# Layer 1 of a two-layer attention and expert kernel: where the expert sums and the remainder run inside a step

**Profiler page.** One profiled execution on the slowest core, in us unless ns is written; L12 is line 12 of the kernel. 1 busy time (PEld: TensorE's weight loads), 2 busy tenths in 40 slices (PEclk: granted clock), 3 DMA queues, 4 the chain that ended last, 5 costly groups with the idle time before them and its releaser, 6 DMA issues. The chain is left out here.

```text
span 2225.7 us, 45380 instructions
## 1 busy us (share of the span) xinstructions
PE 1734.4 (78%) x12879; PEld 1130.4 (51%) x12879; DVE 1488.4 (67%) x4525; ACT 1315.4 (59%) x3396; POOL 989.8 (44%) x1114
## 2 busy tenths in 40 slices
PE   4999998999955999999991677777777777856551
PEld 2555555555534789888880333334344334544441
DVE  5888888888852455555333778988888888953331
ACT  1776776676632566666652677777677777741120
POOL 4266666666661000000007654555555544138883
PEclk9999999999977999999995889999999999978896
DMA  5678877777627966666654767676566565448856
GB/s 143 159 209 226 218 194 201 195 197 194 182 91 226 320 193 200 199 199 200 197 170 134 178 156 188 177 178 163 145 166 161 152 161 143 101 117 195 189 99 111
DMA packets 413089, 390.99 MB, mean 176 GB/s; under 512 B 46640, under 2 KB 385072, under 8 KB 412848
## 3 DMA queue, kind: packets, MB, share of 16 engines
q1 hardware_dynamic: 341888, 259.97, 44.3%
q0 software_dynamic: 37904, 90.22, 16.2%
q10 hardware_dynamic: 33056, 37.90, 5.8%
HBM read 233.74 MB, written 170.16 MB: 181 GB/s over the span
## 5 line engine op out<-in xcount | busy, mean ns | idle before, releaser
L832 ACT ACTIVATE prob<-psE 128x512 f32<-128x512 f32 x1024 | 604.9, 599 | 326.1 <-PE psE L1405 272.5
L1024 DVE TENSOR_REDUCE mx<-psS 128x2 f32<-128x512 f32 x1024 | 686.0, 676 | 151.4 <-PE psS L1394 112.2
L712 POOL DMA_INDIRECT yg<-y_d,posb x256 | 272.4, 1064 | 700.7 <-DVE posb L1066 486.8
L1394 PE MATMUL psS<-k,q 128*128 128x512 bf16 x1024 | 401.2, 394 | 100.8 <-DVE mx L1024 76.7
L1405 PE MATMUL psE<-q,k 128*128 128x256 bf16 x2048 | 401.4, 279 | 24.8 <-ACT prob L832 20.3
L1510 PE MATMUL psE<-wt,xgT 128*128 (+1 forms) x1536 | 327.0, 337 | 1.1 <-ACT xgT L924 0.9
L1346 DVE TENSOR_TENSOR hid<-sil,psE 128x96 f32<-128x96 f32 x384 | 97.5, 254 | 337.1 <-ACT sil L929 311.8
L700 POOL DMA_INDIRECT xs_d<-xr,posi x256 | 251.3, 982 | 126.5 <-ACT prob L832 77.4
L1405 PEld LDWEIGHTS psE<-q,k 128*128 128x128 bf16 x2048 | 187.3, 99 | 208.5 <-ACT prob L832 66.3
L1421 PE MATMUL psO<-prob,v 128*32 128x256 f32 x4096 | 289.4, 402 | 1.0 <-ACT osb L813 1.0
L924 ACT COPY xgT<-psS 128x256 f32<-128x256 f32 x384 | 144.5, 376 | 204.9 <-PE psS L1504 146.0
(11 more groups left out here) (218 smaller groups left out, 2713.7 us busy)
## 6 DMA issues: line engine op xcount, KB each, us to landing
xg<-xs_d SPq DMA_DIRECT2D x320, 128.0 KB, 2.7
y_d<-y_all SPq DMA_DIRECT2D x320, 128.0 KB, 2.4
q<-q_stack_d SPq DMA_DIRECT2D x128, 256.0 KB
k<-k_stack_d SPq DMA_DIRECT2D x128, 256.0 KB
wt<-in_gu ACTq DMA_DIRECT2D x128, 192.0 KB
q_stack_d<-parts SPq DMA_DIRECT2D x64, 192.0 KB
k_stack_d<-parts SPq DMA_DIRECT2D x64, 192.0 KB
wt<-in_dn ACTq DMA_DIRECT2D x128, 96.0 KB
```

The costliest lines, as they stand in the source:

```text
L712: g.indirect_dma_start(yg[:, k, :], None, y0_d[:, :], bass.IndirectOffsetOnAxis(posb[b][:, k:k + 1], 0)).then_inc(d_yg, 16)
L832: a.activation(prob[gr][:, u % 4, :], psE[ring][:, :], ACT.Exp, scale=SCALE).then_inc(s_exp, 1)
L1024: v_.tensor_reduce(mx[b][:, bg // 4, :].rearrange("p (h r) -> p h r", h=2)[:, :, (bg % 4) * 2 + tt], psS[(UNITS * (st.s0 - LAG["smax"]) + ...
L1394: m_.matmul(psS[(UNITS * (st.s0 - LAG["smax"]) + u) % 3][:, :], q2[b][:, bg, tt * P:(tt + 1) * P], k2[b][:, bg, :], start=True, stop=True) ...
```

**Starting point.**

| | before |
|---|---|
| time, median of 3 runs | 2234.99 us (2228.71 to 2237.74) |
| the profiled execution's own time | 2227.42 us |
| its span | 2225.7 us |
| TensorE (PE) busy | 1734.4 us, 78% |
| VectorE (DVE) busy | 1488.4 us, 67% |
| ScalarE (ACT) busy | 1315.4 us, 59% |
| GpSimd (POOL) busy | 989.8 us, 44% |

**Computes.**

```python
x = x + _L0_xattn_ref(_layernorm(x), ctx_2048, ...)   # cross attention, 8 heads of 8 channels, 256 x 256 scores
x = x + _L0_ffn_ref(_layernorm(x), ...)               # 64 experts, the best 8 of each token, weighted
x = x + _L1_xattn_ref(_layernorm(x), ctx_2048, ...)
x = x + _L1_ffn_ref(_layernorm(x), ...)
...
# x, ctx_2048: (64, 64, 256); so 4096 tokens of 256 values
# the part that is in question, in _L0_ffn_ref:
comb = jnp.sum(jax.nn.one_hot(top_idx, E, dtype=x.dtype) * top_w[..., None], axis=1)
...
hmid = hmid * comb.T[:, :, None]
out = jnp.einsum('eti,eih->th', hmid, W_down)
```

**Patch.** In layer 1 ScalarE makes seven of the eight products, from unit 0 on; the eighth becomes one VectorE operation at unit 5, which also adds the residual `xin`. VectorE's remaining three sums stand at units 9 to 11 (four sums at 10 to 13 before). GpSimd's remainder and third part still come behind the eight gathers, but the remainder now also waits for `x2`; in the fill and the drain (steps without the stage attn) both come ahead of the gathers. The gathers are paced a little earlier, and take their row numbers from `row_all` without a copy. Some small operations move to other units.

```diff
-PACE = ((0, 2, 4, 6, 8, 10, 12, 14), (1, 2, 3, 5, 6, 7, 9, 10))
-COMB = 1
-SUM = 10
+PACE = ((0, 2, 4, 6, 8, 10, 12, 14), (1, 2, 3, 4, 5, 6, 7, 9))
+COMB = 0
+SUM = 9
...
 # GpSimd, gather
-                    if k == 0:
-                        hold(pool, s_posb, st.n1("load"))
-                    if st.s0 > LAG["load"]:
-                        hold(pool, s_comb, st.n1("load", K, k + 1 - K))
+                    if k < K - 1:
+                        wait(pool, s_comb, st.n1("load", K - 1, k + 2 - K))
+                    else:
+                        wait(pool, s_sum, st.n1("load", 1, 0))
                     paced(unit)
                     g.indirect_dma_start(yg[:, k, :], None, y0_d[:, :],
-                                         bass.IndirectOffsetOnAxis(posb[b][:, k:k + 1], 0)).then_inc(d_yg, 16)
+                                         bass.IndirectOffsetOnAxis(row_all[:, row(st.pair("load") * K + k, 1)], 0)).then_inc(d_yg, 16)
...
+                def remainder():
+                    if not st.on("front"):
+                        return
                     b = st.buf("front")
                     if L == 0:
                         hold(pool, s_qk, st.n("front"))
+                    else:
+                        hold(pool, s_qr, st.n("front"))
+                        if st.on("comb") and st.on("attn"):
+                            pool.wait_ge(s_x2, st.n1("comb"))
                     hold(pool, s_p1, st.n("front"))
-                    if L == 1:
-                        hold(pool, s_qr, st.n("front"))
                     hold(pool, s_p3, last(st, "front"))
                     g.tensor_tensor(rem[:, :, :], qk[b][:, :, :], parts[b][:, :, 0, :], ALU.subtract).then_inc(s_rem, 1)
...
+                elif st.on("attn"):
+                    for k in range(K):
+                        gather(k, PACE[L][k])
+                    remainder()
+                    third_part()
+                else:
+                    remainder()
+                    third_part()
+                    for k in range(K):
+                        gather(k, PACE[L][k])
...
 # ScalarE
-                    if L == 1 and COMB <= u < COMB + K and st.on("comb"):
+                    if L == 1 and COMB <= u < COMB + K - 1 and st.on("comb"):
...
-                    if L == 1 and u == 3 and st.on("post"):
+                    if L == 1 and u == 10 and st.on("post"):
                         act.wait_ge(s_eq, st.n1("post"))
                         a.mul(hote[:, 1, :, :], hote[:, 0, :, :], part1[:, 0:1]).then_inc(s_hote, 1)
...
-                    if u == 6 and st.on("route"):
+                    if u == (6, 8)[L] and st.on("route"):
...
 # VectorE
-                    if u == 0 and L == 1 and st.on("load"):
-                        hold(dve, d_yg, st.n1("load", 16 * K, 0) - 32 * K)
-                        v_.tensor_copy(posb[st.buf("load")][:, :], row_all[:, row(st.pair("load"), K)])\
-                          .then_inc(s_posb, 1)
...
-                    if u == 9 and st.on("place") and L == 1:
+                    if u == 12 and st.on("place") and L == 1:
...
-                    if u == 10 and st.on("place") and L == 1:
+                    if u == 13 and st.on("place") and L == 1:
...
+                    if L == 1 and u == 5 and st.on("comb"):
+                        b, t = st.buf("comb"), st.pair("comb")
+                        dve.wait_ge(d_yg, st.n1("comb", 16 * K))
+                        dve.wait_ge(d_x[b], st.nbuf("comb"))
+                        wait(dve, s_x2, st.n1("comb", 1, 0))
+                        v_.scalar_tensor_tensor(ys[:, K - 1, :], yg[:, K - 1, :], w_all[:, t * K + K - 1:t * K + K],
+                                                xin[b][:, :], ALU.mult, ALU.add).then_inc(s_sum, 1)
...
                     if L == 1 and u == SUM + 2 and st.on("comb"):
                         b = st.buf("comb")
                         ch.join("two")
-                        dve.wait_ge(d_x[b], st.nbuf("comb"))
-                        ch.add(v_.tensor_tensor(ys[:, 0, :], ys[:, 0, :], xin[b][:, :], ALU.add), "one")
-                    if L == 1 and u == SUM + 3 and st.on("comb"):
-                        b = st.buf("comb")
-                        ch.join("one")
                         wait(dve, d_x2[b], st.nbuf1("comb") - 16)
                         v_.tensor_tensor(x2[b][:, :], ys[:, 0, :], ys[:, 1, :], ALU.add).then_inc(s_x2, 1)
...
-                    if u == 9 and st.on("place"):
+                    if u == (8, 12)[L] and st.on("place"):
...
-                        ch.add(v_.tensor_scalar(tok0[:, :], tok0[:, :], float(P), None, ALU.add))
...
-                    if u == 13 - 2 * L and st.on("back"):
+                    if u == 13 - L and st.on("back"):
...
-                    if u == (9, 14)[L] and st.on("comb"):
+                    if u == (9, 12)[L] and st.on("comb"):
```

More of the change, by code:

```diff
@@ L202, in build @@
         id_acc = sb("id_acc", [P, E])
-        tok0 = sb("tok0", [P, 1])
         power = sb("power", [P, 2])
@@ L291, in build @@
         hote = ab("hote", [P, 2, K, E], BF16)
-        posb = [ab(f"posb{b}", [P, K], I32) for b in range(NB)]
         yg = ab("yg", [P, K, T])
@@ L357, in build @@
         s_eq, s_hote = sem("s_eq"), sem("s_hote")
-        s_posb, s_match = sem("s_posb"), sem("s_match")
+        s_sum, s_match = sem("s_sum"), sem("s_match")
         s_chain = sem("s_chain")
@@ L699, in scatter @@
                         paced(unit)
-                    g.indirect_dma_start(xs_d[:, :], bass.IndirectOffsetOnAxis(posi[b][:, k:k + 1], 0),
+                    g.indirect_dma_start(xs_d[:, :], bass.IndirectOffsetOnAxis(row_all[:, row(st.pair("post") * K + k, 1)], 0),
                                          xr[b][:, 0:T], None).then_inc(d_sent[b], 16)
@@ L705, in gather @@
                         return
-                    b = st.buf("load")
-                    if k == 0:
-                        hold(pool, s_posb, st.n1("load"))
-                    if st.s0 > LAG["load"]:
-                        hold(pool, s_comb, st.n1("load", K, k + 1 - K))
+                    if k < K - 1:
+                        wait(pool, s_comb, st.n1("load", K - 1, k + 2 - K))
+                    else:
+                        wait(pool, s_sum, st.n1("load", 1, 0))
                     paced(unit)
                     g.indirect_dma_start(yg[:, k, :], None, y0_d[:, :],
-                                         bass.IndirectOffsetOnAxis(posb[b][:, k:k + 1], 0)).then_inc(d_yg, 16)
-                def moved(k, unit):
-                    (scatter, gather)[L](k, unit)
+                                         bass.IndirectOffsetOnAxis(row_all[:, row(st.pair("load") * K + k, 1)], 0)).then_inc(d_yg, 16)
                 if st.on("front") or st.on("route"):
@@ L730, in body, with rotated @@
                     g.tensor_tensor(rstd[:, 1, :], below[:, :], rstd[:, 0, :], ALU.mult).then_inc(s_rstd, 1)
[L731 to L736, removed]
+                def rotated():
+                    if L == 0 and st.on("front"):
+                        b = st.buf("front")
                         hold(pool, s_qr, st.n("front"))
@@ L739, in body @@
                         g.tensor_tensor(qk[b][:, :, :], rope[:, 0, :, :], rope[:, 1, :, :], ALU.add).then_inc(s_qk, 1)
-                for k in (4, 5) if L == 0 else (4, 5, 6, 7):
-                    moved(k, PACE[L][k])
-                if st.on("front"):
+                def remainder():
+                    if not st.on("front"):
+                        return
                     b = st.buf("front")
@@ L745, in body, with third_part @@
                         hold(pool, s_qk, st.n("front"))
+                    else:
+                        hold(pool, s_qr, st.n("front"))
+                        if st.on("comb") and st.on("attn"):
+                            pool.wait_ge(s_x2, st.n1("comb"))
                     hold(pool, s_p1, st.n("front"))
-                    if L == 1:
-                        hold(pool, s_qr, st.n("front"))
                     hold(pool, s_p3, last(st, "front"))
                     g.tensor_tensor(rem[:, :, :], qk[b][:, :, :], parts[b][:, :, 0, :], ALU.subtract).then_inc(s_rem, 1)
-                if L == 0:
-                    moved(6, PACE[L][6])
-                if st.on("front"):
+                def third_part():
+                    if not st.on("front"):
+                        return
                     b = st.buf("front")
@@ L758, in body @@
                 if L == 0:
-                    moved(7, PACE[L][7])
+                    for k in (0, 1, 2, 3):
+                        scatter(k, PACE[L][k])
+                    rotated()
+                    for k in (4, 5):
+                        scatter(k, PACE[L][k])
+                    remainder()
+                    scatter(6, PACE[L][6])
+                    third_part()
+                    scatter(7, PACE[L][7])
+                elif st.on("attn"):
[4 more added lines that the diff above has]
```

(30 more changed lines are left out.)

**Outcome.** Run time stayed within half a per cent, up by 0.38%.

The change made the kernel slower, by 0.4%. Its median is 2244.1 us (2226.56 to 2253.95, 42 runs) against 2233.45 us (2221.05 to 2248.0, 42 runs); the ratio over all runs is 1.0038, with a 95% interval of 1.0025 to 1.0051 (the two medians alone give 1.0048). The profiled execution took 2236.4 us, its span is 2234.7 us.

The account below looks back on a forecast made before the run. VectorE, nearest to full at 52.61 of 60 us, was taken to hold up layer 1's lockstep. Gains of 36 us in the steps and 2 us in the fill led to 2197 us, range 2168 to 2229.

Parts of the forecast that it names:

- 2 us net: Layer 1's fill: earlier parts bring pair 0 forward but idle GpSimd before its gathers; 2 us gained, a guess.
- The remainder would be kept off the sums, and their excess would go: Layer 1's steps: waiting for x2 keeps GpSimd's remainder off two VectorE sums, whose excess is 1.09 and 0.94 us.
- VectorE saves 2.2 us per step: Layer 1's 28 steps with sums and attention: VectorE is spared about 2.2 us each, 62 us if all counted.
- a collision that moves to other small operations and leaves a gain of 10 to 20 us: Rival in layer 1's steps: the collision moves to other VectorE operations, gain 10 to 20 us; called more likely, no chance given.
- Six tenths of VectorE's saving count, 36 us: Layer 1's 28 steps: six tenths of VectorE's 62 us shorten the kernel, 36 us, since other lockstep waits take over.
- ScalarE would wait longer for the remainder, 2262 us: Rival: ScalarE waits 1 us longer in 28 steps, collisions only move; about 2262 us, little weight, no chance given.
- One product less on ScalarE: Layer 1's steps: ScalarE loses one of eight products; no separate gain was given for it.

**Why the prediction was wrong.**

The main cause of the slower time is the order on GpSimd in the fill. Putting the remainder and the third part ahead of the eight gathers closes a circle: gathers, landing, ScalarE's products, normalisation, projection, remainder, third part, and only then the next gathers. Three passes of the fill took 21.2, 24.4 and 27.0 us instead of 16.4, 15.9 and 16.0, and layer 1 began its steady steps about 24 us late. Undoing this order alone brought the changed kernel from 2244.1 to 2218.8 us, 0.6% faster than the kernel before; adding this order alone to the kernel before took it from 2233.6 to 2257.5 us. The forecast of 2197 us was 47 us short of the 2244 measured: about 26 us of that lie in the fill (2 gained by forecast, 24 lost), and about 21 in the steady steps (36 by forecast, about 15 gained).

- **The fill: "2 us net" gained, said to be a guess without a row.** This is the step that failed, by its sign. The prediction saw both halves, an earlier first pair and an idle GpSimd, and set one against the other without a price. The traces have the price: the first remainder came 4.66 us earlier (1200.10 instead of 1204.76 us), the second already 3.80 us later (1224.49 instead of 1220.69), and the third 13.98 us later. An early part for one pair delays the gathers of the next, and each further pass adds to the delay.
- **The remainder would be kept off the sums, and their excess would go: right in the outcome.** The last two sums lost their excess (0.403 us instead of 1.347, and a new operation of 0.473 us instead of 1.501). One reading was off: beside the last sum ran GpSimd's third part, and not the remainder.

```profile
1443.39 1.15 POOL L757 TENSOR_TENSOR parts<-rem,parts 128x512 bf16<-128x512 f32 x1 [0.73 <-ACT parts L907]
1443.47 1.35 DVE L1130 TENSOR_TENSOR x<-ys 128x256 f32<-128x256 f32 x1
```

Nor is it shown that the new wait for `x2` was needed: with this wait taken out and the fill order undone the last sum collided again in 10 of 25 steps, and the kernel took 2217.1 us, no slower than with the wait (2218.8).

- **VectorE saves 2.2 us per step: too much.** Its busy time per steady step fell from 20.42 to 19.02 us, by 1.4. About 1 us came back as the collision moved: a rank operation on 128 x 8 integers grew from 0.16 to 0.74 us on average, the cast behind it from 0.16 to 0.46, and another small operation from 0.16 to 0.26. The prediction had named this, a collision that moves to other small operations and leaves a gain of 10 to 20 us, and it happened.
- **Six tenths of VectorE's saving count, 36 us (six tenths of its 62 us are 37): too much.** Without the fill the change gained about 15 us by the medians, 0.4 of 28 x 1.4 us. VectorE's run of operations at units 9 to 13 was on the path, as predicted: before, TensorE waited over 1 us for one of its maxima in every steady step, and after, never longer than 0.92 us. Loading it again with dead sums of 1.88 us per step, whose results nothing reads and which made another operation collide besides, brought waits of up to 2.71 us and took the kernel to 2273.5 us. But a step did not shrink by what VectorE lost: other waits grew. In 300 us TensorE's wait for VectorE's maxima fell from 33.9 to 15.7 us, and its wait for ScalarE's normalised `xn` rose from 2.4 to 18.5.
- **TensorE's clock: not in the prediction.** In the steps with a mean granted clock of 0.97 or more (2.4 GHz nearly throughout) a step took 22.40 us before and 22.12 after, hardly less; but 14 of 23 steps kept this clock after, and 7 before. The falls to 1.2 GHz stood at the wait for a maximum before (17 of 18) and at the wait for `xn` after (8 of 10). So the traces point to the clock for most of the 15 us; no run holds it fixed.
- **Another 0.8 us taken from the operations on 128 x 8 integers**, by moving them back to units 9 and 10, changed nothing (2216.6 us). It proves no slack on VectorE: a third operation collided in their place, and VectorE's busy time per step fell by 0.3 us only.
- **ScalarE would wait longer for the remainder, 2262 us: did not happen.** Its wait for the remainder in the same 300 us fell from 15.7 to 7.8 us.
- **One product less on ScalarE** was counted as nothing, rightly: a dead product of 0.5 us in each step left the kernel at 2216.3 us.

What stays open is why ScalarE's `xn` comes late for TensorE in some steady steps and not in others, how much of the 15 us is the clock, and which of the moved operations brings them; no run takes them one by one.

**What to carry to other kernels.**

Before a stage is moved ahead of the transfers that the next pass needs, follow one whole pass round all engines: if the stage waits for something that the transfers of the last pass feed, the move closes a circle, and overlapped times become a sum. Price a fill by its own rows, since a few passes there can cost more than dozens of steady steps give back. And time taken off the fullest engine is worth only as much as the next link leaves: compare the waits before and after pair by pair. Compare steps at an equal granted clock, too, before a gain is put down to the work that was removed.

**What the runs showed of the hardware.**

An operation on a few numbers can wait out a long one on another engine: VectorE's `tensor_scalar` on 128 x 8 integers took 0.786 us beside GpSimd's remainder and 0.158 away from it, and one on 128 x 64 float32 took 1.14 us beside the third part and 0.242 otherwise. A `tensor_reduce` from PSUM kept its 0.67 us beside the remainder. An indirect gather issued from GpSimd took 2.09 us when it began beside VectorE's sum of 128 x 1024 float32 values (1438.12 us in the kernel before), and 0.95 us as a rule.

The single steps differ by more than the change. Stretches of the kernel after, from one `rstd` to the next (length, each engine's busy us, then the granted clock of TensorE):

```profile
1568.93:1592.99 24.06, 18.47 (x151) 9.57 (x149) 19.39 (x52) 16.95 (x41) 11.41 (x14) 0.93 0.65 156
1592.99:1615.35 22.36, 17.08 (x150) 9.01 (x149) 19.40 (x52) 16.82 (x41) 11.57 (x14) 1.00 0.69 168
```

With the same work the step at a clock of 1.00 (2.4 GHz throughout) is 1.7 us shorter than the one at 0.93 (part of it at 1.2 GHz). How many steps fall to the lower level differs along one profile, and may be why the runs of this kernel spread over 27 us; no run tests it. Between 1320 and 1900 us of the kernel before, 17 of 18 falls to 1.2 GHz came while TensorE waited for one of VectorE's maxima (1.79 us as a rule) or just behind that wait; there were 24 such waits, so a fall does not follow each.
